# A normalised 2-D DCT with a residual: nine of 16 first banks in f16, and batches of 16 groups in a ring of 40

**Trace summary.** The page is one execution under the profiler, slowest core; times in us unless marked ns, Lnnn a source line. Parts: engine busy times, 40 slices in busy tenths (PEclk is TensorE's granted clock), DMA queues, the critical chain, the costliest instruction groups (busy, mean ns, idle before and its releaser), DMA issues.

```text
span 1631.8 us, 54234 instructions
## 1 busy us (share of the span) xinstructions
PE 1600.8 (98%) x21342; PEld 1592.0 (98%) x21342; DVE 1564.5 (96%) x2827; ACT 1309.0 (80%) x2297; POOL 1341.3 (82%) x1549
## 2 busy tenths in 40 slices
PE   6899999999999999999999999999999999999998
PEld 5799999999999999999999999999999999999997
DVE  6899999999999999999999999999999999999995
ACT  4588888888888888888888878888888888888886
POOL 3688888888888888888888888888888888888886
PEclk9999999999999999999999999999999999999999
DMA  9999999999999999999999999999999999999966
GB/s 275 350 351 332 336 337 347 334 337 332 343 339 352 335 340 337 343 341 346 336 339 340 339 352 331 335 348 344 333 335 344 343 340 340 340 335 341 346 197 182
DMA packets 667084, 540.43 MB, mean 331 GB/s; under 512 B 8272, under 2 KB 536784, under 8 KB 666832
## 3 DMA queue, kind: packets, MB, share of 16 engines
q10 hardware_dynamic: 528416, 268.45, 56.2%
q1 hardware_dynamic: 138416, 268.52, 49.1%
HBM read 268.50 MB, written 268.44 MB: 329 GB/s over the span
## 4 chain that ended last, share of the span: by engine, by line
PE 95%; DVE 2%; DMA 0%; issue 0%; ACT 0%; POOL 0%; SPq 0%; DVEq 0%; POOLq 0%; ACTq 0%
PE t_ps L509 47%; PE y_ps L522 14%; PE y_ps L524 14%; PE y_ps L525 14%; PE t_ps L505 3%; PE t_ps L506 3%; PE t_ps L504 3%; DVE part_stats L245 1%; DVE x_ring L334 1%; DMA x_ring<-x_dram 0%; PE chain_ps L535 0%; ACT th L386 0%; ACT t_sb L386 0%; POOL tl L447 0%; SPq L223 0%
## 5 line engine op out<-in xcount | busy, mean ns | idle before, releaser
L447 POOL TENSOR_TENSOR tl<-t_sb,th 128x1024 f16<-128x1024 f32 x512 | 1093.8, 2136 | 232.2 <-ACT t_sb L386 126.7
L509 PE MATMUL t_ps<-dct,x_ring 128*128 128x128 f32 x6728 | 869.8, 280 | 10.9 <-DMA x_ring<-x_dram 6.0
L509 PEld LDWEIGHTS t_ps<-dct,x_ring 128*128 128x128 f32 x6728 | 798.2, 193 | 11.8 <-issue 5.9
L386 ACT ACTIVATE th<-t_ps,inverse 128x512 f16<-128x512 f32 x841 | 582.3, 692 | 168.5 <-PE t_ps L509 146.5
L522 PE MATMUL y_ps<-dh,th 128*128 128x128 f16 x4096 | 712.3, 219 | 2.2 <-POOL tl L447 1.1
L525 PE MATMUL y_ps<-dh,tl 128*128 128x128 f16 x4096 | 712.5, 219 | 0.0
L524 PE MATMUL y_ps<-dl,th 128*128 128x128 f16 x4096 | 712.4, 219 | 0.0
L334 DVE SCALAR_TENSOR_TENSOR x_ring<-y_ps,undo,x_ring 128x1024 f32<-128x1024 f32 x513 | 651.1, 1269 | 12.1 <-PE y_ps L525 11.9
L245 DVE BATCH_NORM_STATS2 part_stats<-x_ring 128x6 f32<-128x512 f32 x1024 | 651.6, 677 | 4.3 <-DMA x_ring<-x_dram 4.3
L386 ACT ACTIVATE t_sb<-t_ps,inverse 128x512 f32<-128x512 f32 x841 | 585.3, 696 | 0.0
L522 PEld LDWEIGHTS y_ps<-dh,th 128*128 128x128 f16 x4096 | 401.5, 98 | 4.4 <-issue 1.7
(11 more groups left out here) (35 smaller groups left out, 577.7 us busy)
## 6 DMA issues: line engine op xcount, KB each, us to landing
out_dram<-x_ring ACTq DMA_DIRECT2D x255, 1024.0 KB, 10.5
x_ring<-x_dram SPq DMA_DIRECT2D x254, 0.5 KB, 9.7
x_ring<-x_dram SPq DMA_DIRECT2D x4, 512.0 KB, 6.6
out_dram<-x_ring ACTq DMA_DIRECT2D x1, 512.0 KB, 5.7
out_dram<-x_ring ACTq DMA_DIRECT2D x2, 256.0 KB, 5.1
dct<-dct_dram SPq DMA_DIRECT2D x1, 64.0 KB, 1.8
```

The source lines that it names most:

```text
L386: last = nc.scalar.activation(into, t, ACT.Identity, scale=gain)
L447: nc.gpsimd.tensor_tensor(tl[:, g % SPLIT_RING, :], t_sb[:, g % T_RING, :], th[:, g % SPLIT_RING, :], ALU.subtract).then_inc(tl_done, 1)
L509: last = nc.tensor.matmul(into, x_ring[:, s, i * P:(i + 1) * P], dct[:, :], start=first, stop=True, skip_group_check=True)
```

**Timings so far.**

- time, median of 3: 1631.58 us (1631.5 to 1631.62)
- the profiled execution: time, span: 1633.55 us, 1631.8 us
- busy: PE, DVE, ACT, POOL: 98%, 96%, 80%, 82%
- low half of x on VectorE (L316): 183 times, mean 952 ns
- low half of t on GpSimd (L447): 512 times, mean 2136 ns
- HBM: 268.50 MB read, 268.44 MB written, 329 GB/s over the span

**Task.**

```python
# x: (16, 256, 128, 128) f32; 32 groups of 8 channels
g = x.reshape(B, 32, 8, 128, 128)
v = (g - mean(g, (2, 3, 4))) / sqrt(var(g, (2, 3, 4)) + 1e-5)
y = einsum('bchw,vw->bchv', v, Wx)        # DCT along the width
out = einsum('bchv,kh->bckv', y, Wy)      # DCT along the height
return x + out
```

**Change tried.** A batch has 16 groups and the ring 40 (before: 8 and 32). The first nine batches are smaller: two of four, seven of eight, so that 448 groups are in batches of 16. In a batch of 16, nine groups have their first bank of stage 1 in f16 (before: three of eight); in the batches of eight behind the first four it is four. Of the nine low halves VectorE makes seven; for the other two ScalarE also writes the scaled x in f32 and GpSimd subtracts. Statistics run 15 groups ahead at first; at every fourth group from 24 to 52 VectorE takes those of one more group, and is 23 ahead from then on.

```diff
-BATCH = 8
-RING = 32
+BATCH = 16
+RING = 40
-FIRST_BATCHES = (BATCH // 2, BATCH // 2)
+FIRST_BATCHES = (4, 4, 8, 8, 8, 8, 8, 8, 8)
-STATS_AHEAD = CHAIN_AHEAD + BATCH
+STATS_AHEAD = CHAIN_AHEAD + 8
+MORE_AHEAD = range(24, 56, 4)
-HALVED_PLACES = (3, 5, 7)
+HALVED_PLACES = (2, 3, 5, 7, 9, 10, 11, 13, 15)
+LOW_BY_DVE = (3, 5, 7, 9, 11, 13, 15)
...
+        x_scaled = sbuf("x_scaled", [P, X_RING_HALVES, BANK], F32)
...
+        by_dve = [g for g in halved_groups if place_in_batch(g)[2] in LOW_BY_DVE]
+        by_pool = [g for g in halved_groups if g not in by_dve]
...
+            def stats_at(g):
+                if g in FIRST_STATS:
+                    return FIRST_STATS[g]
+                first = g + STATS_AHEAD + sum(1 for more in MORE_AHEAD if more < g)
+                return first, first + (2 if g in MORE_AHEAD else 1)
...
-                if x_split_at(g) is not None:
+                if x_split_at(g) in by_dve:
                     low_of_x(x_split_at(g))
                 chain_at(g, 1)
-                for ahead in range(*FIRST_STATS.get(g, (g + STATS_AHEAD, g + STATS_AHEAD + 1))):
+                for ahead in range(*stats_at(g)):
...
-            def high_of_x(g):
+            def split_x(g):
                 (m, b, i), k = place_in_batch(g), halved_number[g] % X_RING_HALVES
                 act.wait_ge(chain_done, m * CHAIN + 12)
                 if last_user(g) is not None:
                     act.wait_ge(t_done, 2 * last_user(g) + 1)
-                    act.wait_ge(xl_done, halved_number[g] + 1 - X_RING_HALVES)
-                nc.scalar.activation(xh[:, k, :], x_ring[:, slot(g), 0:BANK], ACT.Identity,
-                                     scale=inverse[:, b, 1, i:i + 1]).then_inc(xh_done, 1)
+                halves = [xh[:, k, :]]
+                if g in by_pool:
+                    if by_pool.index(g) >= 1:
+                        act.wait_ge(xl_by_pool, by_pool.index(g))
+                    halves.append(x_scaled[:, k, :])
+                for into in halves:
+                    last = nc.scalar.activation(into, x_ring[:, slot(g), 0:BANK], ACT.Identity,
+                                                scale=inverse[:, b, 1, i:i + 1])
+                last.then_inc(xh_done, 1)
...
+            def low_of_x(g):
+                k = halved_number[g] % X_RING_HALVES
+                pool.wait_ge(xh_done, halved_number[g] + 1)
+                if last_user(g) is not None:
+                    pool.wait_ge(t_done, 2 * last_user(g) + 1)
+                pool.sem_inc(waits_passed)
+                nc.gpsimd.tensor_tensor(xl[:, k, :], x_scaled[:, k, :], xh[:, k, :],
+                                        ALU.subtract).then_inc(xl_by_pool, 1)
...
             for g in range(groups):
                 low_of_t(g)
                 take_mean_off(g)
+                if x_split_at(g) in by_pool:
+                    low_of_x(x_split_at(g))
...
                 if halved(g):
-                    pe.wait_ge(xl_done, halved_number[g] + 1)
+                    if g in by_dve:
+                        pe.wait_ge(xl_by_dve, by_dve.index(g) + 1)
+                    else:
+                        pe.wait_ge(xl_by_pool, by_pool.index(g) + 1)
```

More of the change, by code:

```diff
@@ L94, in build @@
     groups = x.shape[0] * x.shape[1] // IMAGES
-    assert groups % RING == 0
     sizes = [*FIRST_BATCHES, *[BATCH] * ((groups - sum(FIRST_BATCHES)) // BATCH)]
@@ L158, in build @@
         xh_done = sem("xh_done")
-        xl_done = sem("xl_done")
+        xl_by_pool = sem("xl_by_pool")
+        xl_by_dve = sem("xl_by_dve")
         t_done = sem("t_done")
@@ L233, in _ @@
             for s in range(RING // PAIR):
-                sp.wait_ge(stored[s], (groups // RING + (2 if s == RING // PAIR - 1 else 0)) * 16)
+                sp.wait_ge(stored[s], ((groups - s * PAIR + RING - 1) // RING + (2 if s == (groups - 1) % RING // PAIR else 0)) * 16)
         @block.vector
@@ L317, in low_of_x @@
                                                scalar=inverse[:, b, 1, i:i + 1], in1=xh[:, k, :],
-                                               op0=ALU.mult, op1=ALU.subtract).then_inc(xl_done, 1)
+                                               op0=ALU.mult, op1=ALU.subtract).then_inc(xl_by_dve, 1)
             def residual(g):
@@ L431, in _ @@
                 if x_split_at(g) is not None:
-                    high_of_x(x_split_at(g))
+                    split_x(x_split_at(g))
             store(groups - PAIR - 1)
```

**Outcome.** Run time went up by 1.2%.

The change made the kernel slower: 1651.99 us (median of 4 runs, 1648.16 to 1652.69) against 1631.6 us, a ratio of 1.0117 (95% interval 1.0105 to 1.0129). The profiled execution took 1651.48 us, its span is 1649.7 us.

The account below looks back on a forecast made before the run. VectorE and TensorE were taken to bind the steady part together, with TensorE setting the new pace. 1631.6 - 29 (steady part) + 9.5 (extra statistics) + 2 (early loads) = 1614 us; predicted 1613, range 1603 to 1630.

Parts of the forecast that it names:

- 29 us won in the steady part: 448 groups in large batches save about 0.065 us each, 29 us, with TensorE setting the pace.
- 11.5 lost early: Early groups: 9.5 us for eight extra groups of statistics on VectorE, and perhaps 2 us for their loads.
- put VectorE at 3.01 us a group: Steady part: VectorE's residuals, statistics, seven low halves and one chain take 48.1 us in 16 groups, 3.01 a group.
- gave ScalarE and GpSimd room: Steady part: GpSimd, 82% busy, and ScalarE, 80%, were said to have room for the new work.
- let TensorE set the pace at 3.04: Steady part: TensorE needs 48.6 us for 16 groups, 3.04 a group, more than VectorE's 3.01.
- TensorE's gain: Stage 1: a first bank in f16 costs 0.25 us less; nine such banks in 16 groups instead of six.
- VectorE's price for the low half: Steady part: each low half costs VectorE 0.95 us, seven of them in 16 groups.
- The extra statistics: Groups 24 to 52: eight extra groups of statistics cost 9.5 us, as VectorE has no slack there.
- The 2 us for early loads: Early part: loads for the extra statistics, at a rate only just reached, 355 GB/s, may cost 2 us more.
- The rival that was named: DMA can't exceed today's rate (338 GB/s, 345 needed): no steady gain, early cost stays, about 1642 us; slower overall had 0.10.

**Why the prediction was wrong.**

Predicted were 1613 us (the sum gives 1614): 29 us won in the steady part (the 448 groups in batches of 16) and 11.5 lost early. Measured were 1652. The steady part won 3 us, 26 too few, and the early part lost 20.8, 9 too many. **The main cause: the steady part kept its old pace, 3.104 us a group against 3.103, because the work that the change gave to VectorE and ScalarE cost more than was reckoned. VectorE's low half takes 1.21 us and not 0.95, as it waits for GpSimd, which fills VectorE to 3.11 us a group; and ScalarE, with two more instructions ahead of a batch's first copies, is late there by 0.49 us a batch. TensorE waits for ScalarE's copies.** The step that failed is the one that put VectorE at 3.01 us a group, gave ScalarE and GpSimd room, and so let TensorE set the pace at 3.04.

**TensorE's gain was over-sized.** The prediction took 0.25 us for a bank in f16 and set TensorE's new pace, worked out, against the old one, measured: 0.065 us a group. In the trace a step takes 3.18 us with stage 1 wholly in f32 and 2.95 to 2.96 with its first bank in f16; without waits that is 3.102 us a group before and 3.058 after, 0.045 x 448 = 20 us and not 29. Had all 20 arrived, 17 more than did, the time would still have been about 1635 us, because of the early part.

**VectorE's price for the low half was a mean over two cases.** The prediction reckoned 48.1 us for 16 groups with 0.95 us for each low half, the old mean. The instruction takes 0.74 us when GpSimd is free, and otherwise ends 0.55 us behind GpSimd's running subtraction. In the changed kernel two of three meet one, more of them near its start, and the mean is 1.21 us. In 16 groups that makes 38.1 for residuals and statistics, 7 x 1.13 from start to start, and 3.7 for the chain: 49.7 us, 3.11 a group, all that the steady part takes. Shown by runs: with the second operand in PSUM every low half takes 0.74 us, and in one order of instructions (the low half ahead of the residual) that changes the time from 1726.2 to 1647.3 us. The Trainium skill, "SBUF — State Buffer", section "SBUF: two separate sides", states this: VectorE with two SBUF inputs and GpSimd share a port pair as "an exclusive lock, not a bandwidth split", held for the whole instruction. The trace agrees, 0.55 us behind the end and never in the middle.

**ScalarE had room by its share of busy time, not at the start of a batch.** The prediction passed it over at 80%. There it waits about 2 us for the chain on VectorE, and the change puts two more instructions of 0.7 us between this wait and the next group's copies; stage 1 of the batch's second group (place 1) then takes 2.33 us instead of 1.84. With these two instructions moved from the third group of a batch to the seventh the kernel took 1642.7 us, 9.3 less, and the stall at place 1 was gone.

**The two hold the steady part together.** In the changed kernel's trace, 300 to 1500 us, 44 steps are longer than usual, 17.8 us in sum, and 35 of them (15.8 us) end with a copy of ScalarE; VectorE's lateness comes in through its chain, for which ScalarE waits. With the low halves' wait taken away alone the kernel took 1647.3 us, 4.7 less, as ScalarE's stall stayed; with the half moved alone over half of its gain came early, and the stall partly went to other places. With both, and the ring opened slowly (the loads held back as in a ring of 32 that grows to 40), it took 1633.2 us, and from group 64 to 508 it needed 1365.5 us, against 1373.9 in the changed kernel and 1377.1 before. So these edits gave back 8.4 us of the steady part. The rest, 0.024 us a group above TensorE's own pace, was only read in that run's trace: at a batch's first group ScalarE has just waited for the chain, and elsewhere (the groups at places 8, 9 and 12 above all) a store's issue of 1.4 to 2.9 us has held it. The prediction had no term for these issues; no run took them away in the steady part.

**The early part: one term right, one mis-sized with another mechanism.** The extra statistics were put at 9.5 us; with these cut to 8 columns the kernel took 1643.8 us, 8.2 less. The 2 us for early loads were too few. With the ring of 40 seven loads and not five were issued between 85 and 117 us, and ScalarE's store issues take 2.5 to 6.6 us each there instead of 0.4; group 24 is 8.8 us late. With the ring opened slowly the kernel took 1644.7 us, 7.3 less. That the loads reach the time through ScalarE's issues is read from the traces, in which the issues and the delay of group 24 shrink together. What is left of the early loss, some 5 us, was only read in part: moving the half away from place 2 also made groups 24 to 56 about 4 us faster.

**The rival that was named was not the cause.** It said that DMA can't sustain more than its old rate, so that the steady part gains nothing, and gave 1642 us (1631.6 + 11.5 is 1643). The steady part gained almost nothing, but for another reason: DMA carried 372 GB/s between 85 and 110 us, and 343 in the steady part when the engines asked for it. DMA had a hand in another way, through the issues that hold ScalarE.

**What to carry to other kernels.**

Where a row's mean lies well above its shortest instances, look for what runs on the other engines when it is long: the old trace showed the same subtraction at 0.74 and at 1.2 us, and the mean hid a wait that more and otherwise placed instances made longer. An engine at 80% has no room at the point where it has just waited; price new work at its place in the order, against the copy that the next engine waits for. A larger ring also changes the first pass: here the loads ran ahead, and an engine that issues stores between its own work was held. Where an engine's wait ends just behind a DMA issue of its own, take the issue for the cause and not the engine that the profile names.

**What the runs showed of the hardware.**

- GpSimd waits for VectorE as well: its correction of eight numbers takes 0.20 us, and 0.64 to 0.74 when it falls on a low half (913.21 us in the kernel after: 0.70). With the low half's second operand in PSUM it takes 0.20 us every time.
- The residual on VectorE, which has as many operands, of 1024 columns, keeps its 1.27 us beside GpSimd; one of its inputs is in PSUM.
- The issue of a 1 MB store on ScalarE takes 0.38 us at its shortest. It took up to 6.58 us with loads queued far ahead, and ScalarE then stood idle for 4.99 us. Between 300 and 1500 us, at 340 GB/s, 53 of the issues before the change and 49 after it took over 1 us; in the run with the low half ahead of the residual (1726.2 us), at 323 GB/s, one did.
- The next instruction of ScalarE starts 0.12 us behind the end of such an issue (in the run with all three edits 44 times in 1200 us after over 0.5 us of idle time, 53 us in all).
- TensorE's granted clock was half, 1.2 GHz, from 113.8 to 117.2 us of the kernel after, behind four us of which TensorE worked 1.40; with the ring opened slowly it is full there.
